# The keys' epsilon as a constant column of the squares, and GpSimd's work on the queries placed behind the first normalised keys

## The diff under test

The tile of squares gets a 129th column that holds 128 times epsilon, set once; the sum over it is then 128 (variance + epsilon), and the factor that is missing is put into the scale of the cross-attention queries (`ln[:, 4:6]`). VectorE's operation `x_variance` is gone, and GpSimd's root waits for the sums. The queries' epsilon is added by GpSimd instead of VectorE (except in the first group). GpSimd takes the root of the first half of the keys ahead of the centring of the queries, and waits for VectorE to have normalised that half before it centres them.

```diff
-        kx_raw, kx_sq = sb("kx_raw", [P, CT, P]), [sb(f"kx_sq{i}", [P, UNIT, P]) for i in range(2)]
+        kx_raw, kx_sq = sb("kx_raw", [P, CT, P]), [sb(f"kx_sq{i}", [P, UNIT, P + 1]) for i in range(2)]
...
             def qk_roots(f):
+                if f:
+                    pool.wait_ge(s["qk_stat"], 2 * f + 2)
+                    pool.tensor_scalar(qk_mv[:, :, 1], qk_mv[:, :, 1], EPS, None, ALU.add).then_inc(s["qk_eps"], 1)
                 pool.wait_ge(s["qk_eps"], f + 1)
...
             def x_roots(f, i):
                 t0, t1 = ((0, HALF_TILES), (HALF_TILES, CT))[i]
-                pool.wait_ge(s["x_eps"], 2 * f + i + 1)
+                pool.wait_ge(s["x_summed"], UNITS * f + 2 * i + 2)
...
                 if project:
                     qk_roots(f)
+                    x_roots(f, 0)
+                    pool.wait_ge(s["x_normed"], 2 * f + 1)
                     qk_centred(f)
-                    x_roots(f, 0)
                     qk_normed(f)
                     x_roots(f, 1)
...
-                act.activation(kx_sq[m % 2][0:r, 0:n], ps[:, :, 0:P], ACT.Square).then_inc(s["x_squared"], 1)
+                act.activation(kx_sq[m % 2][0:r, 0:n, 0:P], ps[:, :, 0:P], ACT.Square).then_inc(s["x_squared"], 1)
...
-            def x_variance(f, i):
-                t0, t1 = ((0, HALF_TILES), (HALF_TILES, CT))[i]
-                dve.wait_ge(s["x_summed"], UNITS * f + 2 * i + 2)
-                dve.tensor_scalar(ssq[:, t0:t1], ssq[:, t0:t1], 1.0 / P, EPS, ALU.mult, ALU.add).then_inc(s["x_eps"], 1)
-
             def x_stats(f, m):
                 n, r = unit_rows(m)
                 t0 = UNIT * m
+                if (f, m) == (0, 0):
+                    dve.wait_ge(s["pad_set"], 1)
                 dve.wait_ge(s["x_squared"], UNITS * f + m + 1)
                 dve.tensor_reduce(ssq[0:r, t0:t0 + n], kx_sq[m % 2][0:r, 0:n], AX.X, ALU.add).then_inc(s["x_summed"], 1)
-                if m % 2:
-                    x_variance(f, m // 2)
...
                 last.then_inc(s["qk_stat"], 1)
-                dve.wait_ge(s["qk_stat"], 2 * f + 2)
-                dve.tensor_scalar(qk_mv[:, :, 1], qk_mv[:, :, 1], EPS, None, ALU.add).then_inc(s["qk_eps"], 1)
...
             layernorm_stats(dve, nm, LN_ABC, x_res, stats, mv)
+            for z in kx_sq:
+                dve.memset(z[:, :, P:], P * EPS)
...
-            dve.tensor_scalar(ln[:, 4:6], ln[:, 4:6], ln[:, 6:7], P ** -0.5, ALU.mult, ALU.mult).then_inc(s["consts_ready"], 1)
+            dve.tensor_scalar(ln[:, 4:6], ln[:, 4:6], ln[:, 6:7], 1.0, ALU.mult, ALU.mult).then_inc(s["consts_ready"], 1)
```

More of the change, by code:

```diff
@@ L775, in attention_two @@
         names = ("consts_in own_in wp_in wp_hi_done wp_split memsets consts_ready pad_set qk_copied qk_stat qk_eps "
-                 "qk_rms qk_centred qk_normed qk_turned q_hi qk_lo x_squared x_copied x_summed x_eps x_rms x_normed kx_hi "
+                 "qk_rms qk_centred qk_normed qk_turned q_hi qk_lo x_squared x_copied x_summed x_rms x_normed kx_hi "
                  "max_self rsum_self norm_self max_part max_cross sum_cross rsum_cross diag_ready rows_ready rows_copied "
```

## What the kernel has to compute

```
def _ln(x, w, b):
    mu = jnp.mean(x, axis=-1, keepdims=True)
    var = jnp.mean(jnp.square(x - mu), axis=-1, keepdims=True)
    return (x - mu) * jax.lax.rsqrt(var + EPS) * w + b
...
kvx = jnp.einsum('bsi,oi->bso', cond, w_kv_x)
kx, vx = jnp.split(kvx, 2, axis=-1)
kx = _ln(kx.reshape(b, sc, g, d), kxln_w, kxln_b)
...
xout = _gqa(qx, kx, vx).reshape(b, s, nh * d)
```

## Where the time went without the edit

| what | value |
|---|---|
| time, median of 3 runs | 434.8 us (433.32 to 435.08) |
| the profiled execution's own time | 434.38 us |
| its span | 432.7 us |
| TensorE busy | 377.5 us (87%) |
| VectorE (DVE) busy | 289.8 us (67%) |
| ScalarE (ACT) busy | 251.5 us (58%) |
| GpSimd (POOL) busy | 228.7 us (53%) |
| VectorE adds epsilon to the queries' variance (L1213), 165 to 385 us | 7 times, mean 1948 ns |
| VectorE scales the keys' sums and adds epsilon (L1157), 165 to 385 us | 6 times 8 columns, mean 1036 ns; 7 times 5 columns, mean 370 ns |
| GpSimd multiplies one column (L931) | mean 193 ns |

### Profiler output for the unedited kernel

One profiled execution on the slowest core, in us unless ns is written; L12 is line 12 of the kernel. 1 busy time (PEld: TensorE's weight loads), 2 busy tenths in 40 slices (PEclk: granted clock), 3 DMA queues, 4 the chain that ended last, 5 costly groups with the idle time before them and its releaser, 6 DMA issues. The chain is left out here.

```text
span 432.7 us, 6862 instructions; the slowest of 8 cores (429.1 to 432.7 us)
## 1 busy us (share of the span) xinstructions
PE 377.5 (87%) x2572; PEld 346.5 (80%) x2572; DVE 289.8 (67%) x586; ACT 251.5 (58%) x449; POOL 228.7 (53%) x225
## 2 busy tenths in 40 slices
PE   1998899998858787899999999999999999979392
PEld 1988788997857786789899899899899899968251
DVE  2175759767667887758768768669669665653554
ACT  3435364452413746777677687678868877684122
POOL 1444839462834425678738737737737733733030
PEclk9999999999868899999999999999999999999766
DMA  7740470801003122004106006001321301010000
GB/s 194 235 158 0 152 242 1 245 2 48 2 0 100 51 94 100 2 2 171 73 1 211 34 0 238 8 0 51 109 87 50 121 11 42 0 48 2 0 0 14
DMA packets 7376, 31.34 MB, mean 72 GB/s; under 512 B 2096, under 2 KB 2224, under 8 KB 5040
## 3 DMA queue, kind: packets, MB, share of 16 engines
q1 hardware_dynamic: 7344, 30.91, 21.3%
HBM read 30.77 MB, written 0.13 MB: 71 GB/s over the span
## 5 line engine op out<-in xcount | busy, mean ns | idle before, releaser
L139 PE MATMUL b_slot<-wb_hi,ctx_features_hi 128*128 128x256 f32 (+1 forms) x208 | 62.5, 301 | 1.1 <-PEq L156 1.1
L140 PE MATMUL b_slot<-wb_lo,ctx_features_hi 128*128 128x256 f32 (+1 forms) x208 | 59.1, 284 | 0.0
L141 PE MATMUL b_slot<-wb_hi,ctx_features_lo 128*128 128x256 f32 (+1 forms) x208 | 58.7, 282 | 0.0
L1516 PE MATMUL b_slot<-pT,vx 128*128 128x256 f32 (+1 forms) x208 | 50.0, 379 | 0.0
L727 POOL TENSOR_TENSOR wb_lo<-wb_raw,wb_hi 128x1536 fp32r<-128x1536 f32 (+1 forms) x16 | 39.3, 2464 | 19.0 <-ACT wb_hi L721 19.0
L1516 PEld LDWEIGHTS b_slot<-pT,vx 128*128 128x128 f32 (+1 forms) x208 | 38.1, 190 | 3.8
L1231 DVE TENSOR_REDUCE mxp<-b_slot 128x1 f32<-128x800 f32 (+1 forms) x32 | 31.0, 986 | 15.1 <-PE b_slot L141 14.9
L139 PEld LDWEIGHTS b_slot<-wb_hi,ctx_features_hi 128*128 128x128 f32 (+1 forms) x208 | 39.0, 188 | 1.6 <-issue 1.3
L1034 ACT ACTIVATE probs_cross<-b_slot,mxx 128x800 f32<-128x800 f32 (+1 forms) x32 | 29.4, 926 | 17.8 <-DVE mxx L1235 17.4
L140 PEld LDWEIGHTS b_slot<-wb_lo,ctx_features_hi 128*128 128x128 f32 (+1 forms) x208 | 38.9, 187 | 0.6
L141 PEld LDWEIGHTS b_slot<-wb_hi,ctx_features_lo 128*128 128x128 f32 (+1 forms) x208 | 39.0, 188 | 0.0
(11 more groups left out here) (306 smaller groups left out, 1182.2 us busy)
## 6 DMA issues: line engine op xcount, KB each, us to landing
wb_raw<-dram_w_group SPq DMA_DIRECT2D x8, 1024.0 KB, 9.3
vg_raw<-dram_abc_vg SPq DMA_DIRECT2D x4, 1024.0 KB, 8.0
wp_raw<-dram_w_proj SPq DMA_DIRECT2D x8, 512.0 KB, 4.3
sqk_raw<-dram_abc_sqk SPq DMA_DIRECT2D x3, 768.0 KB, 5.6
wo_raw<-dram_abc_wo SPq DMA_DIRECT2D x4, 512.0 KB, 4.9
ff_raw<-dram_w_gate SPq DMA_DIRECT2D x2, 1024.0 KB, 6.4
ff_raw<-dram_w_up SPq DMA_DIRECT2D x2, 1024.0 KB, 7.1
ff_raw<-dram_w_down SPq DMA_DIRECT2D x2, 1024.0 KB, 6.6
```

Source lines behind the costliest of these rows:

```text
L139: pe.matmul(out, lh, rh, start=first, stop=False, **kw)
L140: pe.matmul(out, lh, rl, start=False, stop=False, **kw)
L141: return pe.matmul(out, ll, rh, start=False, stop=last, **kw)
L1516: last = pe.matmul(at("OX", g)[:, 0, 0:2 * P], vx[g % 2][0:r, t], pT[m % 2][0:r, i], start=t == 0, stop=t == CT - 1)
```

## A guess before measuring

The matrix engine was taken to nearly set the pace in groups 1 to 6. Five or six groups at 0.35 us give 1.8 to 2.1 us, the prologue perhaps 0.2: 434.8 - 2.1 = 432.7 us, 8 in 10 between 430.2 and 434.6.

## Timing with the edit

The kernel now needs 0.69% more time.

The changed kernel takes 437.24 us (median of 5 runs, 436.43 to 438.09), the kernel before in the same comparison 434.27 us (433.32 to 435.08). The ratio is 1.0069, with a 95% interval of 1.0054 to 1.0084: about 3 us slower, where a small gain was forecast. Three executions of the experiments further down (one of 9 and two of 11) fell into a slower state, 451.51 to 472.56 us with one die at a granted clock of 0.80 to 0.92, and are left out of the medians, ratios and intervals here.

A forecast was written before the change was run, and what follows sets the result against it.

The forecast's parts named there:

- the wait for the keys goes: Matrix engine before the first-half key transposes: its wait, 0.84 us in the group shown, 4.0 us in sum, would disappear.
- a wait for the queries comes back: Matrix engine before the query transposes: about 0.46 of the 0.84 us would return, as queries are processed only after keys.
- the sum of the queries' chain: GpSimd's two query operations from 307.9 end at 310.9; with a 0.14 us hand-over, transposes start at about 311.0.
- start of the keys' root: On GpSimd: free at about 304.9 after query epsilon (0.2 us) and root (1.33 us); keys' root can run from 305.0.
- normalisation of the keys: On the vector engine: no longer held by GpSimd's query multiply, it would run from 306.75 to 307.85 instead of taking 2.41 us.
- from centring to multiply on GpSimd: Query centring and multiply on GpSimd: two operations of about 1.48 us, from 307.9 to 310.9, with no gap counted between.
- The add's price: Query epsilon on GpSimd: estimated at 0.2 us from its one-column multiply of 0.19 us.
- all groups alike: Matrix engine's groups: some 0.35 us gained in each of five or six groups, 1.8 to 2.1 us together.
- VectorE's epsilon add was off the path: The 2.7 us of query epsilon on the vector engine lie beside GpSimd's weight subtraction; nothing was counted for removing them.
- The rival way to a slower time: Keys' normalisation still 2.41 us: queries ready at 312.3, five groups lose 4.7 us, 439.5 us; slower by over 0.5% got 0.08.

## Looking back

### Why the prediction was wrong

The main cause of the measured loss (437.24 us against 434.27 us) is GpSimd's chain ahead of the query transposes, which the change made longer than the slack that it opened: 0.67 us for the epsilon add with its hand-overs at the front, and 1.41 us in each group in which GpSimd waits for the normalised keys before it works on the queries. TensorE waits 1.04 us for the queries in the group looked at (g = 4), where it had waited 0.84 us for the keys. With the add alone put back on VectorE the ratio to the kernel before fell from 1.0069 to 1.0018; with GpSimd's wait for the keys alone taken away it fell to 0.9987. With the add kept and the old order put back it was 1.0107. So the add is harmful in either order, and the wait is what keeps the new order from paying for it.

TensorE's waits for keys and queries, summed from 165 to 400 us, rise and fall with these times: 4.7 us before, 6.8 us in the changed kernel, 4.7 us with the add back on VectorE, 2.3 us without GpSimd's wait, 8.0 us with the add in the old order.

**Right: the wait for the keys goes.** It was said that GpSimd's root of the keys could start as soon as the sums are final and that the keys' normalisation, no longer beside GpSimd's query multiply, would take about 1.1 us instead of 2.41 us. It took 1.23 us, and TensorE did the key transposes at 309.53 without a wait.

**Right: a wait for the queries comes back.** It was foreseen, from the order alone, that centring and multiply behind the keys would end after TensorE needs them.

**Wrong: its size.** The step that failed is the sum of the queries' chain, put at a start of about 311.0 and a wait of 0.46 us. Measured were 311.60 and 1.04 us; TensorE itself arrived at 310.56, 0.03 us behind the forecast. Three terms were too small:

| term | forecast | measured |
|---|---|---|
| start of the keys' root | 305.0 (add 0.2 us, then the sums release it) | 305.31 (add and hand-overs 0.67 us; GpSimd is the last to be ready) |
| normalisation of the keys | 1.10 us | 1.23 us |
| from centring to multiply on GpSimd | 0 | 0.14 us (308.37 + 1.47 = 309.84, next start 309.98) |

These make 0.31 + 0.13 + 0.14 = 0.58 us, the difference between the two waits; every other term came within 0.05 us. The add's price came from a one-column multiply of 0.19 us without a hand-over. In the last group, where VectorE only sums squares beside it (363.57, 0.68 us), the add takes 0.25 us:

```profile
363.86 0.25 POOL L887 TENSOR_SCALAR qk_mv<-qk_mv 128x6 f32<-128x6 f32 x1
```

In the five before it the add takes 0.50 us; in the group looked at it starts at 303.41 just behind VectorE's subtraction (303.38, 0.43 us), which ends at 303.81.

The Trainium skill, "SBUF — State Buffer", section "Who interferes with whom", says that a VectorE instruction with two SBUF inputs contends with a GpSimd instruction that reads SBUF, that the ports the two share are an exclusive lock, and that the order of issue decides who blocks. The trace agrees: the add ends 0.10 us after the subtraction that started 0.03 us ahead of it.

**Wrong: all groups alike.** The gain was counted for five or six groups, with 0.35 us each. In the last group TensorE had not waited for the keys before, so nothing could be gained; the new wait of 0.71 us was pure loss, and the group became 0.99 us longer. That loss belongs to the order and not to the add: GpSimd waits 3.18 us for the keys' sums there, and with the add back on VectorE the wait was still 0.70 us. The other groups became about 0.3 us longer each (31.57 to 31.87 us behind the one looked at). From the first group's query transposes to the last group's, which spans six groups, it was 187.77 us before and 190.16 us after. In the first group, whose order the change leaves alone, TensorE waits 1.07 us for the queries where it was 0.66 us.

**Right, and worth little: VectorE's epsilon add was off the path.** It was put at 2.7 us; in the group looked at it took 2.64 us beside GpSimd's weight subtraction, and 0.17 us in the last group, where nothing of GpSimd's ran beside it. The timeline of the kernel before, group 4:

```profile
297.62 3.52 POOL L727 TENSOR_TENSOR wb_lo<-wb_raw,wb_hi 128x1536 fp32r<-128x1536 f32 x1 [1.84 <-ACT wb_hi L721]
298.52 2.64 DVE L1213 TENSOR_SCALAR qk_mv<-qk_mv 128x6 f32<-128x6 f32 x1
301.08 0.21 DVE L669 TENSOR_SCALAR y_self<-y_self 128x256 bf16<-128x256 bf16 x1
```

When it went, the next VectorE operation stood in its place:

```profile
297.69 3.53 POOL L727 TENSOR_TENSOR wb_lo<-wb_raw,wb_hi 128x1536 fp32r<-128x1536 f32 x1 [1.85 <-ACT wb_hi L721]
298.47 2.82 DVE L669 TENSOR_SCALAR y_self<-y_self 128x256 bf16<-128x256 bf16 x1
```

This is the timeline of the changed kernel, group 4. The rounding L669, 0.21 us before, now takes 2.82 us and ends at 301.29, with GpSimd's subtraction (301.22). Nearly all of the busy 2.64 us was waiting, so moving the operation freed nothing here and put its real work on the chain that TensorE waits for.

The rival way to a slower time that was named, a normalisation that stays at 2.41 us, did not happen; the loss came by the same chain, but through its other terms. What stays open is the rest of the 3.0 us beyond the six groups (2.4 us) and the first group's wait (0.4 us), and 0.28 us of the last group's 0.99 us, which stand in no wait that the trace names.

### What to carry to other kernels

An operation that looks long may be a short one that is held by another engine; removing it can move the hold to the next operation, as here, while the engine that receives it pays the real price plus the hand-overs, which here was 0.67 us for six columns (0.42 us in the last group, where the add took 0.25 us instead of 0.50 us). When work is reordered to clear one wait, add up the displaced operation's whole chain, hand-overs included, against its own deadline: 0.58 us of small terms turned a forecast gain into a loss here. And look at each group on its own, since one without the old wait can only lose.

### What the runs showed that was not expected

Both sides of the VectorE and GpSimd conflict show in one kernel, the changed one with GpSimd's wait for the keys taken out: VectorE's multiply of the keys takes 2.41 us (1.23 us in the changed kernel), held by GpSimd's centring, and the GpSimd operation after it takes 2.27 us instead of 1.47 us. By these times VectorE got in between two GpSimd operations that are only 0.14 us apart (303.75 + 1.47 = 305.22, next start 305.36). Overlap was still cheaper than keeping the two apart: from the first to the last query transposes it took 186.16 us with the collision and 190.16 us with the wait that avoids it.
